# PE takes the FFN's steps in pairs, with four tiles of g instead of three

## The chip, the cores and the metric

The kernel runs on one core of a Trainium2 chip. The metric is the device time of one execution in microseconds (us). An image's period below is one round of the main loop; there are 32 images.

## The reference

For each of 32 images (256 channels, 64 x 64 tokens) the reference does, in this order:

- a layer norm over the channels, and on it a gated maximum of two affine branches, whose coefficients come from the mean over the tokens by a small two-layer network; the result is added to x;
- a second layer norm over the channels, a router's score for each of the 4096 tokens, and the choice of the 2047 best by exact top-k;
- for the chosen tokens a feed-forward network (FFN): 256 -> 1024, gelu (tanh form), 1024 -> 256, weighted by the score, and added to the normalised token;
- the sum of both goes back to where the token was.

All of it is in float32; the kernel computes the FFN's first product from a high and a low part of weights and data (three products, `w_hi*x_hi`, `w_lo*x_hi`, `w_hi*x_lo`), the second one in float32.

## The kernel before

Four images are in work at once. In the period of image b (the code's offsets) the FFN of image b runs, the router and the choice of image b+1, the convolution branch and the second norm of image b+2, and the first norm's statistics of image b+3. The FFN is cut into 4 chunks of 512 tokens with 8 blocks of 128 hidden units each, so a period has 32 steps (`STEPS`). Of step s the text calls the first product **F(s)** (line 557: six matmuls of 128x512 into one of two banks, `h_ps`) and the second product **S(s)** (line 572: four matmuls of 128x256, which the trace shows as eight, since each float32 product goes in two passes). ScalarE's gelu (line 647) turns the bank of F(s) into the tile g of step s, and S(s) reads that tile. S runs `LAG = 2` steps behind F. At each chunk's first S two more matmuls (line 570) set the bias.

The other work is cut into stages, and a table of numbers (`AT`, by `plan`) gives each stage a half step, a slot, on each engine. Slot 2s is step s, slot 2s+1 its second half. Every engine walks through the steps and takes its stages in the table's order; what it must wait for it waits for there, and all behind it on that engine waits too. The stages that matter here, with the slot on PE in a period:

- **XT0 to XT3** (slots 61, 13, 29, 45): transposes the rows of an FFN chunk (`un`, line 448). ScalarE loads and normalises those rows in stage XN (line 633), rounds the transposed bank to `xs_hi` (line 640), and VectorE computes `xs_lo` (line 880).
- **CV0 to CV7** (slots 28, 33, 38, 43, 48, 53, 58, 63): transposes a chunk of tokens (`T`, line 448) into two banks, one for each half of the channels. For each bank ScalarE computes a branch (line 626), VectorE the maximum with the other branch (line 797), which frees the bank, and when both are done VectorE adds them to X (line 803, `s_x2`).
- **N20 to N27** (slots 31, 36, 41, 46, 51, 56, 61, and 2 of the next period): transposes X back (line 448; it waits for both halves of `s_x2`) and computes the router's scores (line 525, sixteen small matmuls in the trace). ScalarE copies the banks to T (line 602).
- **NORM** (slot 20) sums the normalised tokens into two banks (line 477), VectorE copies these sums (line 766), and **SUM** (slot 21) reduces them (line 488).
- TK and RANK, SE: a few small matmuls each for the top-k and the gate.

XT, CV, N2 and NORM share a ring of two banks (`aux_ps`): each half of a stage takes the bank that was used two halves ago, and `bank_of` waits until that one has been read. A stage with two halves that stands right behind another one therefore waits for the other's readers:

```python
def bank_of(p, job, h):
    last = p.bank_before(job + (h,))
    ...
        elif kind == "CV":
            pe.wait_ge(s_max, 2 * CHUNKS * b + 2 * k + i + 1)
```

SyncE issues the loads, also in the table's order. The load of the rows of chunk 3 (RL3) and four loads of tokens (LT4 to LT7) stand behind loads of X (LX6, LX7), which wait for the router's scores of N22 and of N23.

Of the kernel before, what the change touches and what calls it, by code (L numbers as in the profile page):

```python
# [14 lines left out]
P = 128  # L15
DMA = 16
LAG = 2
G_RING = 3
AUX = 2
TURN = 3  # L20
X_RING = 4
# [74 lines left out]
def metaformer_kernel(nc, x, x_tokens, conv_w1, conv_b1, conv_w2, conv_b2, router_w, router_b, ffn_w1, ffn_b1,  # L96
# [11 lines left out]
    STEPS = FCHUNKS * HB  # L108
# [15 lines left out]
    with ctx:  # L124
        def sb(name, shape, dt):
            return ctx.enter_context(nc.sbuf_tensor(name, shape, dt))
# [8 lines left out]
        w2 = sb("w2", [P, HB, C], F32)  # L135
        g = [sb(f"g{r}", [P, CHUNK], F32) for r in range(G_RING)]
        rows = [sb(f"rows{r}", [P, 4, ROW], F32) for r in range(2)]
# [181 lines left out]
        def later(b, least):  # L319

            return type(b) is not int or b >= least

        def tokens(k, n=CHUNK):
            return slice(k * n, (k + 1) * n)

        def g_place(q, s):
            return (q * STEPS + s) % G_RING

# [110 lines left out]
        def _(pe):  # L439
# [108 lines left out]
            def first_product(p, s):  # L548
                h, f, bank = s % HB, s // HB, h_ps[s % 2]
                if h == 0:  # L550
                    pe.wait_ge(s_xslo, 2 * FCHUNKS * p.b + 2 * f + 2)
                if s >= 2 or -1 in p.offsets:
                    pe.wait_ge(s_g, STEPS * p.b + s - 1)
                n = 0
                for half in range(HALVES):
                    for w, v in ((w1_hi, xs_hi), (w1_lo, xs_hi), (w1_hi, xs_lo)):
                        m = nc.tensor.matmul(bank[:], w[:, half, h * P:(h + 1) * P], v[f % 2][:, half, :],  # L557
                                             start=(n == 0), stop=(n == 5))
                        n += 1
                m.then_inc(s_h, 1)  # L560

            def second_product(b, q, s):
                h, f, r = s % HB, s // HB, g_place(q, s)
                pe.wait_ge(s_g, STEPS * b + s + 1)
                for i in range(4):
                    half = i // 2
                    if h == 0 and i % 2 == 0:
                        if later(b, 1) or f > 0:
                            pe.wait_ge(s_y, 2 * (FCHUNKS * b + f) - 1 + half)
                        nc.tensor.matmul(y_ps[half][:], ones_r[:], b2_pair[:], start=True, stop=False,  # L570
                                         skip_group_check=True)
                    m = nc.tensor.matmul(y_ps[half][:, (i % 2) * C:(i % 2 + 1) * C], g[r][:, tokens(i, P)],  # L572
                                         w2[:, h, :], start=False, stop=(h == HB - 1), skip_group_check=True)
                    if h == HB - 1 and i % 2 == 1:
                        m.then_inc(s_mm2, 1)

            def period(p):
                ffn = 0 in p.offsets
                for s in range(STEPS):
                    if ffn:  # L580
                        first_product(p, s)
                    for job in p.jobs("PE", 2 * s):
                        stage(p, job)
                    if s < LAG and -1 in p.offsets:
                        second_product(*p.image(-1), STEPS + s - LAG)
                    if s >= LAG and ffn:
                        second_product(*p.image(0), s - LAG)
                    for job in p.jobs("PE", 2 * s + 1):
                        stage(p, job)

            run(pe, period)

        @block.scalar
# [380 lines left out]
```

## Time and profile before

| | |
|---|---|
| median of 3 runs | 5061.5 us (5058.41 to 5062.65) |
| the profiled execution | 5068.73 us, span 5066.9 us |
| mean granted clock of TensorE | 0.961 of 2.4 GHz |
| TensorE (PE) busy | 4703.5 us, 93% of the span |
| VectorE (DVE) busy | 2967.3 us, 59% |
| ScalarE (ACT) busy | 2222.8 us, 44% |
| GpSimd (POOL) busy | 1528.7 us, 30% |
| chain that ended last | PE 82%, DMA 8%, DVE 4%, ACT 2% |

Busy times are sums of the spans in which an engine had work in it. Matmuls overlap, so their durations are longer than the distance from one's start to the next one's start; in a row of matmuls it is the distance that tells how fast PE goes.

### The profile page before, as it was taken

How to read it: one execution, taken by the hardware profiler on the slowest of the kernel's cores; microseconds unless marked ns; L12 is line 12 of the kernel's file. 1: busy time of each engine (PE TensorE's matmuls, PEld its weight loads, DVE VectorE, ACT ScalarE, POOL GpSimd, SP SyncE). 2: the span in 40 equal slices, each digit the busy share in tenths (PEclk: the TensorE clock that was granted, in tenths of full speed). 3: DMA queues.
4: the chain of work that ended last, by engine and by line, in shares of the span. 5: the costliest groups of instructions: out<-in, count | busy, mean ns of one | idle time of the engine just before them, and what ended most of it. 6: DMA issues, size and time to landing. Idle time of an engine off the chain costs nothing.

```text
span 5066.9 us, 82294 instructions
## 1 busy us (share of the span) xinstructions
PE 4703.5 (93%) x26692; PEld 4017.3 (79%) x26692; DVE 2967.3 (59%) x8879; ACT 2222.8 (44%) x3906; POOL 1528.7 (30%) x1541
## 2 busy tenths in 40 slices
PE   4599999999999999999999999999999999999998
PEld 3588888888888888888888888888788788888877
DVE  4666655566656566655566655566655666565531
ACT  2344444444444444444444444444443444443422
POOL 0222233332233332233332233332233321333331
PEclk9699999999999999999999999999999999999999
DMA  3333343443343443343443343443343433333321
GB/s 126 129 123 121 105 139 116 138 137 119 111 138 115 136 137 122 111 138 118 130 138 121 111 138 109 138 137 113 107 136 122 141 120 110 127 128 120 113 80 38
DMA packets 436244, 615.32 MB, mean 121 GB/s; under 512 B 42560, under 2 KB 314626, under 8 KB 435740
## 3 DMA queue, kind: packets, MB, share of 16 engines
q1 hardware_dynamic: 362012, 473.69, 29.3%
q0 software_dynamic: 73728, 135.56, 7.4%
q8 instruction: 237, 3.88, 0.3%
q14 instruction: 267, 2.19, 0.1%
HBM read 339.41 MB, written 337.64 MB: 134 GB/s over the span
## 4 chain that ended last, share of the span: by engine, by line
PE 82%; DMA 8%; DVE 4%; ACT 2%; issue 2%; SPq 1%; POOL 1%; DVEq 0%; ACTq 0%; POOLq 0%
PE psum L572 30%; PE psum L557 26%; PE psum L448 11%; PE psum L525 9%; DMA rows<-x_table 4%; DMA T<-x_tokens 3%; PE psum L477 2%; PE psum L570 1%; ACT un L633 1%; DVE X L803 1%; DVE branch L797 1%; DVE stats L747 1%; ACT branch L626 1%; PE psum L488 1%; SPq L378 1%
## 5 line engine op out<-in xcount | busy, mean ns | idle before, releaser
L572 PE MATMUL psum<-w,g 128*128 128x256 f32 x8192 | 1991.7, 384 | 0.0
L572 PEld LDWEIGHTS psum<-w,g 128*128 128x128 f32 x8192 | 1547.8, 192 | 231.3
L647 ACT ACTIVATE g<-psum,fb 128x512 f32<-128x512 f32 x1024 | 702.0, 686 | 1947.3 <-PE psum L557 1931.5
L427 POOL DMA_INDIRECT out<-y_out,row_id x512 | 504.5, 985 | 2937.3 <-DVE y_out L893 2810.8
L415 POOL DMA_INDIRECT x_table<-T,index x1024 | 1023.1, 999 | 597.5 <-issue 597.5
L557 PE MATMUL psum<-xs_hi,w_hi 128*128 128x512 f32 x2048 | 979.0, 478 | 0.6 <-issue 0.6
L797 DVE SCALAR_TENSOR_TENSOR branch<-psum,coef,branch 128x512 f32<-128x512 f32 x512 | 363.4, 749 | 987.9 <-ACT branch L626 986.9
L557 PE MATMUL psum<-xs_hi,w_lo 128*128 128x512 f32 x2048 | 833.8, 407 | 0.0
L557 PE MATMUL psum<-xs_lo,w_hi 128*128 128x512 f32 x2048 | 833.2, 407 | 0.0
L609 ACT ACTIVATE T<-T,offset,rstd 128x256 f32<-128x256 f32 x1024 | 528.7, 594 | 0.0
L525 PEld LDWEIGHTS psum<-rw,X 128*128 128x128 f32 x4096 | 512.1, 203 | 0.0
L525 PE MATMUL psum<-rw,X 128*128 128x1 f32 x4096 | 504.8, 253 | 0.0
L747 DVE BATCH_NORM_STATS2 stats<-T 128x6 f32<-128x256 f32 x1024 | 358.3, 412 | 241.9 <-DMA T<-x_tokens 241.5
L557 PEld LDWEIGHTS psum<-xs_lo,w_hi 128*128 128x128 f32 x2048 | 400.0, 195 | 98.3
L626 ACT ACTIVATE branch<-psum,coef 128x512 f32<-128x512 f32 x512 | 370.4, 772 | 218.1 <-PE psum L448 215.9
L557 PEld LDWEIGHTS psum<-xs_hi,w_hi 128*128 128x128 f32 x2048 | 402.2, 196 | 78.1 <-issue 0.8
L557 PEld LDWEIGHTS psum<-xs_hi,w_lo 128*128 128x128 f32 x2048 | 403.0, 197 | 62.4
L754 DVE BATCH_NORM_STATS2 stats<-T 128x6 f32<-128x256 f32 x1024 | 359.9, 412 | 123.1 <-ACT T L602 121.5
L448 PE MATMUL psum<-ident,X 128*128 128x128 f32 x2048 | 298.0, 290 | 122.7 <-DVE X L803 92.9
L602 ACT COPY T<-psum 128x512 f32<-128x512 f32 x512 | 279.1, 587 | 277.3 <-PE psum L448 276.5
L448 PEld LDWEIGHTS psum<-ident,X 128*128 128x128 f32 x2048 | 252.7, 150 | 182.0 <-DVE X L803 61.3
L803 DVE SCALAR_TENSOR_TENSOR X<-branch,coef,X 128x512 f32<-128x512 f32 x512 | 359.9, 745 | 0.0
(112 smaller groups left out, 3577.0 us busy)
## 6 DMA issues: line engine op xcount, KB each, us to landing
T<-x_tokens SPq DMA_DIRECT2D x256, 512.0 KB, 6.4
X<-x SPq DMA_DIRECT2D x256, 512.0 KB, 4.4
out<-T SPq DMA_DIRECT2D x256, 512.0 KB, 3.6
rows<-x_table SPq DMA_DIRECT2D x128, 520.0 KB, 3.8
x_table<-T,index POOLq DMA_INDIRECT x1024
out<-y_out,row_id POOLq DMA_INDIRECT x512, 3.5
T<-ffn_w SPq DMA_DIRECT2D x1, 1024.0 KB, 5.5
w<-ffn_w SPq DMA_DIRECT2D x1, 1024.0 KB, 7.9
```

The lines of the kernel that those rows point to most:

```text
L415: pool.indirect_dma_start(x_table[q], IndirectOffsetOnAxis(ap=index[:, j:j + 1], axis=0), T[q][:, j, :], None, bounds_check=CHOSEN - 1, oo ...
L427: pool.indirect_dma_start(out, IndirectOffsetOnAxis(ap=row_id[r][:, i:i + 1], axis=0), y_out[r][:, i, :], None, bounds_check=ROWS - 1, oob ...
L448: return nc.tensor.matmul(out, src, ident[:], is_transpose=True, skip_group_check=True, **flags)
L525: m = nc.tensor.matmul(gate_ps[:, col:col + 1], X[:, h, tokens(4 * (k % X_RING) + j, P)], rw[:, h:h + 1], start=(h == 0), stop=(h == HALVE ...
L557: m = nc.tensor.matmul(bank[:], w[:, half, h * P:(h + 1) * P], v[f % 2][:, half, :], start=(n == 0), stop=(n == 5))
L572: m = nc.tensor.matmul(y_ps[half][:, (i % 2) * C:(i % 2 + 1) * C], g[r][:, tokens(i, P)], w2[:, h, :], start=False, stop=(h == HB - 1), sk ...
L609: a = nc.scalar.activation(row, row, ACT.Identity, bias=offset1[:, j:j + 1], scale=rstd[0][:, j:j + 1])
L626: nc.scalar.activation(branch[h][:], p.bank(job, h)[:], ACT.Identity, bias=coef[:, h, 3:4], scale=coef[:, h, 2:3]).then_inc(s_branch, 1)
L647: nc.scalar.activation(g[g_place(p.q, s)][:], bank[:], ACT.Gelu_apprx_tanh, bias=fb1[:, h:h + 1]).then_inc(s_g, 1)
L747: ins = nc.vector.bn_stats(stats[0][:, j, :], T[q][:, j, 0:C])
L797: nc.vector.scalar_tensor_tensor(branch[h][:], p.bank(job, h)[:], coef[:, h, 0:1], branch[h][:], ALU.mult, ALU.max).then_inc(s_max, 1)
L803: nc.vector.scalar_tensor_tensor(at, branch[h][:], coef[:, h, 1:2], at, ALU.add, ALU.add).then_inc(s_x2, 1)
```

## The change

PE takes two steps together: F(s) and F(s+1) in a row, then the stages of slots 2s and 2s+1, then S(s-2) and S(s-1) in a row, then the stages of slots 2s+2 and 2s+3. Before, F(s), the stages of slot 2s, S(s-2) and the stages of slot 2s+1 followed each other. F(s+1) now comes ahead of S(s-2), so that one more tile of g is in use, and the ring has four. The order on the other engines stays as it was.

```diff
-G_RING = 3
+G_RING = 4
...
             def period(p):
                 ffn = 0 in p.offsets
-                for s in range(STEPS):
+                for s in range(0, STEPS, 2):
                     if ffn:
                         first_product(p, s)
-                    for job in p.jobs("PE", 2 * s):
+                        first_product(p, s + 1)
+                    for job in p.jobs("PE", 2 * s) + p.jobs("PE", 2 * s + 1):
                         stage(p, job)
-                    if s < LAG and -1 in p.offsets:
-                        second_product(*p.image(-1), STEPS + s - LAG)
-                    if s >= LAG and ffn:
-                        second_product(*p.image(0), s - LAG)
-                    for job in p.jobs("PE", 2 * s + 1):
+                    for n in (s, s + 1):
+                        if s < LAG and -1 in p.offsets:
+                            second_product(*p.image(-1), STEPS + n - LAG)
+                        if s >= LAG and ffn:
+                            second_product(*p.image(0), n - LAG)
+                    for job in p.jobs("PE", 2 * s + 2) + p.jobs("PE", 2 * s + 3):
                         stage(p, job)
```

Two places in PE's order follow. In these rows `ident,T` is a CV stage, `ident,un` an XT stage, `ident,X` with `rw,X` an N2 stage, and L572 `x4` is one S; rows without a matmul set up or make a wait.

The first place is step 14 of a period, with CV0, a top-k count and XT2. Before:

```order
1169 L448 MATMUL psum<-ident,T 128x128 x4
1170 L529 REGISTER_ALU
1171 L530 MATMUL psum<-count,ones_b 128x15
1172 L572 MATMUL psum<-w,g 128x256 x4
1173 L540 REGISTER_ALU
1174 L459 ISA
1175 L448 MATMUL psum<-ident,un 128x128 x4
```

And in the changed kernel:

```order
1124 L448 MATMUL psum<-ident,T 128x128 x4
1125 L529 REGISTER_ALU
1126 L530 MATMUL psum<-count,ones_b 128x15
1127 L540 REGISTER_ALU
1128 L459 ISA
1129 L448 MATMUL psum<-ident,un 128x128 x4
```

The S that stood between CV0 and XT2 has gone behind XT2.

The second place is what stands ahead of N24, in steps 25 (before) and 24 (the pair). Before, with the end of F(25):

```order
1298 L557 MATMUL psum<-xs_hi,w_hi 128x512
1299 L557 MATMUL psum<-xs_hi,w_lo 128x512
1300 L557 MATMUL psum<-xs_lo,w_hi 128x512
1301 L572 MATMUL psum<-w,g 128x256 x4
1302 L513 REGISTER_ALU
1303 L459 REGISTER_ALU
1304 L448 MATMUL psum<-ident,X 128x128 x8
1305 L525 MATMUL psum<-rw,X 128x1 x8
```

And in the changed kernel, with CV4 at its head:

```order
1242 L448 MATMUL psum<-ident,T 128x128 x8
1243 L572 MATMUL psum<-w,g 128x256 x8
1244 L513 REGISTER_ALU
1245 L459 REGISTER_ALU
1246 L448 MATMUL psum<-ident,X 128x128 x8
1247 L525 MATMUL psum<-rw,X 128x1 x8
```

F(25) has gone ahead of CV4, and S(22) and S(23) stand in a row ahead of N24. Between N23 and N24 there were S(21), F(24), CV4, S(22), F(25), S(23); now there are F(24), F(25), CV4, S(22), S(23), since S(21) has gone ahead of N23.

## Rows read from the trace of the kernel before

**Rows 1.** PE's waits, 350 to 4800 us: releaser, total us, times, longest.

```profile
PE psum L448 <- DVE branch L797: 141.1, 30, 6.7
PE psum L448 <- DVE X L803: 40.4, 29, 2.7
PE psum L448 <- DVE xs_lo L880: 28.1, 29, 1.1
```

**Rows 2.** Groups of PE's instructions by line: busy us, mean ns of one.

```profile
L557 PE MATMUL psum<-xs_hi,w_hi 128*128 128x512 f32 x2048 | 979.0, 478 | 0.6 <-issue 0.6
L557 PE MATMUL psum<-xs_hi,w_lo 128*128 128x512 f32 x2048 | 833.8, 407 | 0.0
```

**Rows 3.** PE in order of time, an F, an S, an F: start, us.

```profile
2508.06 0.39 PE L557 MATMUL psum<-xs_lo,w_hi 128*128 128x512 f32 x1
2508.29 1.89 PE L572 MATMUL psum<-w,g 128*128 128x256 f32 x8
2509.83 0.58 PE L557 MATMUL psum<-xs_hi,w_hi 128*128 128x512 f32 x1
2510.25 0.39 PE L557 MATMUL psum<-xs_hi,w_lo 128*128 128x512 f32 x1
2510.48 0.40 PE L557 MATMUL psum<-xs_lo,w_hi 128*128 128x512 f32 x1
```

**Rows 4.** PE in order of time, the last three S of the execution.

```profile
5052.14 5.34 PE L572 MATMUL psum<-w,g 128*128 128x256 f32 x24
```

**Rows 5.** From CV1 on: PE, then ACT, then DVE, in order of time.

```profile
2601.82 1.04 PE L448 MATMUL psum<-ident,T 128*128 128x128 f32 x8
...
2602.45 1.45 ACT L626 ACTIVATE branch<-psum,coef 128x512 f32<-128x512 f32 x2 [1.48 <-PE psum L448]
...
2603.26 1.42 DVE L797 SCALAR_TENSOR_TENSOR branch<-psum,coef,branch 128x512 f32<-128x512 f32 x2 [2.12 <-ACT branch L626]
2604.60 1.41 DVE L803 SCALAR_TENSOR_TENSOR X<-branch,coef,X 128x512 f32<-128x512 f32 x2
```

**Rows 6.** PE in order of time, at the first image: SUM behind NORM.

```profile
173.86 1.05 PE L488 MATMUL psum<-ones_f,sums 128*128 128x1 f32 x8 [0.56 <-DVE sums L766]
```

**Rows 7.** PE in order of time, one period: N22, XT3, S(21), N24, bias, CV5.

```profile
2620.20 1.84 PE L525 MATMUL psum<-rw,X 128*128 128x1 f32 x16
...
2634.75 1.97 PE L448 MATMUL psum<-ident,un 128*128 128x128 f32 x8 [5.48 <-DVE branch L797]
...
2642.19 1.97 PE L572 MATMUL psum<-w,g 128*128 128x256 f32 x8
...
2652.54 1.09 PE L448 MATMUL psum<-ident,X 128*128 128x128 f32 x8 [1.24 <-DVE X L803]
...
2656.66 0.39 PE L570 MATMUL psum<-b_pair,ones_r 128*128 128x512 f32 x1
...
2658.84 1.04 PE L448 MATMUL psum<-ident,T 128*128 128x128 f32 x8
```

**Rows 8.** What came late in that period: ACT's XN3, SyncE's LT4 to LT7, DVE.

```profile
2631.17 2.07 ACT L633 ACTIVATE un<-rows 128x256 f32<-128x256 f32 x4 [6.90 <-DMA rows<-x_table]
...
2643.20 2.66 SPq L338 DMA_DIRECT2D T<-x_tokens  x4
...
2648.38 1.41 DVE L747 BATCH_NORM_STATS2 stats<-T 128x6 f32<-128x256 f32 x4 [6.18 <-DMA T<-x_tokens]
```

**Rows 9.** PE in order of time: N26 and the S behind it; N24 and CV5.

```profile
2524.94 1.25 PE L448 MATMUL psum<-ident,X 128*128 128x128 f32 x8 [0.96 <-DVE xs_lo L880]
...
2530.64 2.04 PE L572 MATMUL psum<-w,g 128*128 128x256 f32 x8
...
3111.24 1.96 PE L448 MATMUL psum<-ident,X 128*128 128x128 f32 x8 [2.73 <-DVE X L803]
...
3122.36 1.04 PE L448 MATMUL psum<-ident,T 128*128 128x128 f32 x8
```

**Rows 10.** Stretches of 3 us behind N26 in two periods; PEclk third from the end.

```profile
2527.00:2530.00 3.00, 3.00 (x13) 2.61 (x14) 2.42 (x13) 0.00 (x0) 0.00 (x0) 0.59 0.00 0
3142.00:3145.00 3.00, 3.00 (x24) 2.87 (x25) 2.31 (x11) 1.14 (x2) 0.00 (x0) 1.00 0.00 0
3145.00:3148.00 3.00, 3.00 (x19) 2.61 (x18) 0.88 (x5) 0.76 (x2) 0.00 (x0) 1.00 0.01 3
```

## The prediction

> **What bounds the kernel now.** PE is busy 93% of the span and carries 82% of the chain that ended last, so the time is the sum of PE's work and PE's waits; a wait that the change adds or takes away on PE counts in full. I read PE's list of waits first. In the steady part there are three kinds, about one of each in a period [rows 1]: XT3 waits 4.7 us (141.1 / 30) for the maximum of CV3, N24 waits 1.4 us (40.4 / 29) for X, and N26 waits 1.0 us for XT0's bank. No wait for a tile of g is among them, so the fourth tile alone buys nothing and is costed at zero.
>
> Then I read PE's order of time for what an alternation of F and S costs. The first matmul of an F behind an S lasts 0.58 us and its neighbours 0.39 and 0.40 [rows 3]; over the kernel that kind of matmul is busy 145 us longer than the next kind (979.0 against 833.8) [rows 2]. That looks like a price of switching. By starts it is none. Three S in a row at the end of the execution, 24 matmuls, last 5.34 us [rows 4], one S of eight lasts 1.89 [rows 3]; the 16 more take 3.45 us, 0.216 each, so an S among S takes 1.725 us. Inside an F the starts lie 0.23 apart (2510.25, 2510.48), and F to S is 0.23 too (2508.06, 2508.29). From the start of S at 2508.29 to the second matmul of the next F at 2510.25 there are 1.96 us: 1.725 for eight matmuls and 0.235 for the ninth. The long matmul was only accepted early and waited for its predecessor. **Switching costs 0**, and pairing gives nothing back there.
>
> Lastly I read what follows each wait, for the clock. After N26's wait of 0.96 us the granted clock falls to half (1.2 GHz; 0.59 as a mean of three us) [rows 10], and N26, an F and the way to the next S take 5.70 us (2524.94 to 2530.64) [rows 9]; the same sequence behind a wait without a fall takes 4.12 us (2652.54 to 2656.66) [rows 7]. A fall there costs 1.6 us.
>
> **The change part by part.** PE's instructions are the same in number and kind: F takes 1.41 us (six times 0.235), S 1.725, a CV stage 0.87 (eight transposes), with these on PE 1:1. What changes is what stands between two stages that wait for each other through ScalarE and VectorE. I went through all such pairs of a period; most get as much cover or more. N27 moves behind S(31), with 6.3 us of F, F, S, S behind CV7; the top-k counts keep at least 2.9 us of cover. Five get less. The chains they wait for come from CV1, with its neighbours idle [rows 5]: the transposes start at 2601.82, VectorE's first maximum ends 2.2 us later (2603.26 plus half of 1.42), the second 2.86 us later, and X is whole 4.2 us later (2604.60 + 1.41); I allow 0.05 us more until PE goes on behind a maximum and 0.1 behind X.
>
> 1. *SUM behind NORM.* S(8) stood between; now SUM follows at once and waits for VectorE's copy. Where the two stand so in the first image, the wait is 0.56 us [rows 6]. **0.55.** Bounds 0 (as before) and 0.56.
> 2. *XT2 behind CV0.* S(12) stood between. XT2's first half needs the first maximum, 2.24 us after CV0's start, and PE is free after 0.90: 1.34 us. Its second half starts when the second maximum is done, at 2.91, 0.23 us after the first half's end. **1.57.** The nearest row is N26 behind XT0, 0.96 [rows 9]; bounds 0.96 and 1.57, and I take the chain worked out.
> 3. *N22 behind CV2.* S(17), F(20) and S(18) stood between, now F(20) and F(21). X is there at 4.19 + 0.1 = 4.3 us, PE at 0.87 + 2.82 = 3.69. **0.6**, bounds 0 and 0.63.
> 4. *N24.* DVE's statistics of LT4 stand ahead of CV4's maximum. LT4 is issued at 2643.20, 1.0 us after N23's end (2642.19, where S(21) starts) [rows 7, 8], behind the load of X that waits for N23's scores. The tokens land, VectorE starts at 2648.38, and N24 goes at 2652.54: 10.35 us after N23's end, whatever PE does meanwhile. PE's cover shrinks by S(21), so the wait grows by **1.73**, from 1.4 to 3.1 us on average. Bounds 1.4 and 1.73.
> 5. *XT0 behind CV6.* XN0 stands behind CV6's branch on ScalarE. The branch ends 2.08 us after CV6's start [rows 5], the four activations of XN take 2.07 [rows 8]: 4.1 us. PE is there at 0.87 + 2.82 = 3.69. **0.4**, bounds 0 and 0.5. N26 behind it waits 0.96 as before.
>
> XT3, the longest wait, stays: its rows are loaded behind N22's scores (N22's small matmuls start at 2620.20, XN3 had idled 6.90 us for the rows, XT3 goes at 2634.75) [rows 7, 8], and between N22 and XT3 PE has two F, two S and CV3 before and after. Sum of the five: 4.85 us a period. The FFN of an image and the convolution of the image two on stand together in 30 periods (32 images less two): **+146 us**.
>
> 6. *The clock at N24.* A wait of 2.73 us at N24 is followed by a fall: from N24 to CV5 it took 11.12 us (3111.24 to 3122.36) [rows 9], without a fall 6.30 (2652.54 to 2658.84) [rows 7], so 4.8 more. In that period the later fall at N26 did not come (1.00 in both stretches) [rows 10], which gives 1.6 back: 3.2 net. With 3.1 us on average the new wait lies nearer to 2.73 than to the 1.24 without a fall, so I charge 3.2 in every period; what such long waits cost already (the longest of 29 is 2.7, the mean 1.4) is 0.3 a period at most if three had it. **2.9 x 30 = +87 us.** Bounds 0 and 4.8 a period.
>
> At XT2 there is a rule that speaks against the change. In the rows, N26's wait is as short as 0.96 us and the clock falls all the same; transposes stand ahead of it and behind it. The Trainium skill (TensorE: Matmul & The Clock Gate, Part 4: PE-mode transpose) says that transposes do not count as busy for the clock in the way matmuls do. By that rule XT2's new wait, with CV0's transposes ahead and XT2's behind, brings a fall of its own; the trace agrees at N26 (0.59), and at XT2 no run shows it yet. The price of one fall of N26's kind is 1.6 us, 48 us in all; I leave it out of the sum, since behind XT2 two S follow and no small matmuls as behind N26, and make it a rival.
>
> Sum: 146 + 87 = 233 us. The profiled execution took 5068.73, 7 us (0.14%) above the median of the three runs; the gain or loss is the same against either, so I set it on the median: 5061.5 + 233 = 5294.5, **5295 us**. About 0.2%, 10 us, is what a measurement of this kernel can tell from no change.
>
> **The rivals.**
> - *Waits without more falls.* The five waits come, the clock does as before: 5061.5 + 146 = 5208. For it: 1.24 us at N24 brought no fall. Against: 2.73 did.
> - *More falls.* At XT2 too (+48: 5343), and N26's fall still comes behind N24's (another +48: 5391).
> - *Faster.* The 0.142 us by which an F's first matmul is longer (145 us over 1024 steps) is a real price; half of the alternations go, 73 us, and the five waits are hidden because VectorE and ScalarE run ahead: 4988. It decides for faster as soon as the waits add up to less than 73 / 30 = 2.4 us a period. Against: the starts in [rows 3, 4], and chains of 2.2 to 4.2 us behind a CV stage [rows 5], which no engine shortens by running ahead, since each link needs the one before it.
> - *Nothing.* Switching costs 0 and the waits hide under work I have not counted: 5062.
>
> **How the numbers follow.** Forecast 0.52, waits alone 0.22, more falls 0.16, faster 0.06, nothing 0.04. So slower 0.90, within 0.2% 0.04, faster 0.06. The range reaches down to waits at their lower bounds (0.96 at XT2, 1.4 at N24 and half of the three others, 0.8: 3.15 us a period, 95 us, 5156) and up to the second case of falls (5391): **5160 to 5400**. It leaves out the last two cases and some of the edges.
>
> **What would show it.** In the profile after: PE's line for XT (line 448 from `un`) waits twice more in a period, 1.6 us behind CV0 and 0.4 behind CV6; line 488 waits 0.5 us for the sums; the waits for X number two in a period, 0.6 and 3.1 us; the mean clock is lower than 0.961. The first matmul of F has half of its long instances (979 falls toward 905) and the time does not follow. Wrong would be: no new waits at these five places, or starts that show S to F dearer than 1.96 us, or a wait for g or for F's bank, which I expect nowhere.

## The result and the profile after

The changed kernel took 5251.6 us (median of 4 runs, 5243.67 to 5264.44), the kernel before 5062.1 us beside it (4 runs, 5058.41 to 5067.57): a ratio of 1.0376 with a 95% interval of 1.0352 to 1.04. It is 190 us slower; forecast were 233, with 5160 to 5400 as the range. The profiled execution of after took 5243.67 us, 8 below its median, and that of before lay 7 above its own, so the two traces differ by only 175 us of span. All that follows explains these 175.

The page's head and the busy times, and the line of the core with its granted clock:

```profile
span 5241.9 us, 82294 instructions
...
PE 4766.9 (91%) x26692; PEld 4046.3 (77%) x26692; DVE 2981.4 (57%) x8879; ACT 2213.3 (42%) x3906; POOL 1523.0 (29%) x1541
```

```profile
core 0: 5241.9 us, clock 0.956
```

PE is busy 63 us longer than before (4766.9 against 4703.5) with the same instructions, and idle for the other 112. The idle part is the new waits. The busy part holds more time at half clock, and short waits inside a stage: XT2's eight transposes last 1.32 us below, against 1.04 where nothing waits. The mean clock hardly shows the loss: 0.956 after 0.961.

PE's waits of the changed kernel, 350 to 5000 us: releaser, total us, times, longest (lines behind 579 stand two higher than before).

```profile
PE psum L448 <- DVE branch L799: 155.2, 59, 6.7
PE psum L448 <- DVE X L805: 103.1, 58, 4.1
PE psum L448 <- DVE xs_lo L882: 29.2, 30, 1.1
PE psum L488 <- DVE sums L768: 15.9, 29, 0.5
PE psum L448 <- ACT un L635: 10.0, 30, 0.3
```

Against [rows 1] two lines are new (the sums, and `un` at XT0), and two have twice as many waits: L799 now holds XT3 and XT2, L805 holds N24 and N22. There is still no wait for a tile of g or for F's bank.

The same groups as in [rows 2]:

```profile
L557 PE MATMUL psum<-xs_hi,w_hi 128*128 128x512 f32 x2048 | 896.2, 438 | 6.4 <-issue 6.4
L557 PE MATMUL psum<-xs_hi,w_lo 128*128 128x512 f32 x2048 | 833.9, 407 | 0.0
```

The long first matmul of an F has lost half of its long instances (979.0 to 896.2 us busy), and the kernel's time went the other way.

PE in order of time, one period of the changed kernel: SUM; CV0, XT2 and the S behind it; N22 and the S behind it; XT3; N24 to CV5; XT0 and N26.

```profile
2520.32 1.05 PE L488 MATMUL psum<-ones_f,sums 128*128 128x1 f32 x8 [0.55 <-DVE sums L768]
...
2535.31 1.04 PE L448 MATMUL psum<-ident,T 128*128 128x128 f32 x8
...
2537.57 1.32 PE L448 MATMUL psum<-ident,un 128*128 128x128 f32 x8 [1.21 <-DVE branch L799]
2538.73 3.62 PE L572 MATMUL psum<-w,g 128*128 128x256 f32 x16
...
2565.84 1.09 PE L448 MATMUL psum<-ident,X 128*128 128x128 f32 x8 [0.49 <-DVE X L805]
2566.77 1.95 PE L525 MATMUL psum<-rw,X 128*128 128x1 f32 x16
2568.58 5.27 PE L572 MATMUL psum<-w,g 128*128 128x256 f32 x16
...
2580.29 1.32 PE L448 MATMUL psum<-ident,un 128*128 128x128 f32 x8 [2.76 <-DVE branch L799]
...
2597.94 1.09 PE L448 MATMUL psum<-ident,X 128*128 128x128 f32 x8 [3.08 <-DVE X L805]
2598.86 3.21 PE L525 MATMUL psum<-rw,X 128*128 128x1 f32 x16
...
2606.62 1.03 PE L448 MATMUL psum<-ident,T 128*128 128x128 f32 x8
...
2624.51 1.09 PE L448 MATMUL psum<-ident,un 128*128 128x128 f32 x8 [0.34 <-ACT un L635]
2626.56 1.25 PE L448 MATMUL psum<-ident,X 128*128 128x128 f32 x8 [0.96 <-DVE xs_lo L882]
```

The two S behind XT2 last 3.62 us, the two behind N22 5.27: the latter ran in part at half clock. The scores behind N24 last 3.21 us instead of 1.84 ([rows 7], same instructions). The windows of the same period, 3 us each, the granted clock third from the end:

```profile
2535.00:2538.00 3.00, 1.79 (x16) 1.45 (x14) 1.24 (x2) 1.45 (x2) 0.00 (x0) 1.00 0.00 0
2538.00:2541.00 3.00, 2.99 (x18) 2.51 (x16) 2.94 (x8) 1.76 (x3) 0.00 (x0) 1.00 0.00 0
...
2568.00:2571.00 3.00, 3.00 (x12) 2.55 (x12) 1.72 (x6) 0.20 (x1) 2.39 (x3) 0.56 0.34 65
...
2598.00:2601.00 3.00, 3.00 (x20) 3.00 (x20) 3.00 (x9) 1.07 (x2) 0.85 (x1) 0.68 0.10 30
2601.00:2604.00 3.00, 3.00 (x11) 2.61 (x11) 1.07 (x4) 0.00 (x0) 2.09 (x4) 0.50 0.12 40
2604.00:2607.00 3.00, 3.00 (x12) 2.33 (x12) 0.00 (x0) 0.69 (x1) 2.39 (x3) 0.68 0.21 74
```

Full speed (2.4 GHz) at XT2, half (1.2 GHz) in part behind N22, and half in the middle of the 9 us behind N24.

A period can be cut at the starts of its stages on PE. The table gives the mean of 29 periods of each trace from one start to the next; where an F or an S changed sides of a cut, it is put back at its distance from start to start (1.41 and 1.725 us, from the prediction).

| from, to | before | after | put back | difference | what the prediction had there |
|---|---|---|---|---|---|
| NORM, CV0 | 18.67 | 19.20 | 0 | +0.53 | SUM 0.55 |
| CV0, N21 | 18.06 | 19.64 | 0 | +1.58 | XT2 1.57 |
| N21, N22 | 11.99 | 10.90 | +1.725 | +0.63 | N22 0.6 |
| N22, XT3 | 14.72 | 14.53 | 0 | -0.19 | XT3 unchanged, 0 |
| XT3, N23 | 4.13 | 5.94 | -2.04 | -0.23 | 0 |
| N23, N24 | 13.35 | 13.02 | +1.725 | +1.40 | N24 1.73 |
| N24, N25 | 12.36 | 16.27 | -1.41 | +2.50 | fall at N24, 4.8 less 0.3 |
| N25, N26 | 13.53 | 12.34 | +1.725 | +0.53 | XT0 0.4 |
| N26, N27 | 12.88 | 14.15 | -2.04 | -0.77 | fall at N26, -1.6 |
| N27, NORM | 32.68 | 32.36 | +0.31 | 0 | 0 |
| a period | 152.37 | 158.37 | 0 | +5.98 | 7.75 |

30 periods of 5.98 are 179 us. Four of the rows need a word. N24's wait itself grew by 1.68 (1.39 to 3.07 on average); the row from N23 shows 1.40, as a tail of a fall behind XT3 (0.28: 6.07 from N23 to CV4 on average, 5.79 at the shortest) ended there before. From N22 to XT3 the way is as long as before, though XT3's wait went from 4.78 to 4.06 us: the clock now falls behind N22 in 8 of 29 periods (2568 to 2571 above), which makes the work in front of XT3 longer by 0.47 and costs nothing, since XT3 would have waited for its rows. The row from XT3 to N23 follows from it: in the same 8 periods no fall comes behind XT3 (4.6 us, clock 1.00), in the other 21 one does (6.5 us on average), and before it came in all 29. N23 itself waits in neither kernel (0.02 us at most). And the row from N26 holds 0.2 us in which PE waited for its own instructions (`L557 <- issue`, 6.4 us in 30 periods, 0.6 before), so that the clock there gave back 0.98.

### The profile page after: what moved, and what is told of

Read it like the earlier page. It is cut to its first block, busy times and chain, and to the rows that moved or that the text cites. A ratio compares the mean times of both kernels' runs of the same rounds, so it can differ in the third digit from the quotient of the medians.

```text
span 5241.9 us, 82294 instructions
## 1 busy us (share of the span) xinstructions
PE 4766.9 (91%) x26692; PEld 4046.3 (77%) x26692; DVE 2981.4 (57%) x8879; ACT 2213.3 (42%) x3906; POOL 1523.0 (29%) x1541
## 4 chain that ended last, share of the span: by engine, by line
PE 77%; DMA 7%; DVE 7%; issue 4%; ACT 3%; SPq 1%; POOL 1%; ACTq 0%; DVEq 0%; POOLq 0%
PE psum L572 30%; PE psum L557 22%; PE psum L448 10%; PE psum L525 9%; DMA rows<-x_table 4%; DMA T<-x_tokens 3%; DVE X L805 2%; PE psum L477 2%; ACT branch L628 2%; DVE branch L799 2%; DVE stats L749 1%; PE psum L570 1%; ACT un L635 1%; PE psum L488 1%; SPq L338 1%
## 5 line engine op out<-in xcount | busy, mean ns | idle before, releaser
L572 PE MATMUL psum<-w,g 128*128 128x256 f32 x8192 | 1941.2, 389 | 0.0
L572 PEld LDWEIGHTS psum<-w,g 128*128 128x128 f32 x8192 | 1572.1, 195 | 217.3
L799 DVE SCALAR_TENSOR_TENSOR branch<-psum,coef,branch 128x512 f32<-128x512 f32 x512 | 363.5, 749 | 1067.8 <-ACT branch L628 1066.8
L557 PE MATMUL psum<-xs_hi,w_hi 128*128 128x512 f32 x2048 | 896.2, 438 | 6.4 <-issue 6.4
L557 PE MATMUL psum<-xs_hi,w_lo 128*128 128x512 f32 x2048 | 833.9, 407 | 0.0
L557 PE MATMUL psum<-xs_lo,w_hi 128*128 128x512 f32 x2048 | 830.2, 405 | 0.0
L525 PEld LDWEIGHTS psum<-rw,X 128*128 128x128 f32 x4096 | 529.4, 209 | 0.0
L525 PE MATMUL psum<-rw,X 128*128 128x1 f32 x4096 | 521.9, 257 | 0.0
L557 PEld LDWEIGHTS psum<-xs_hi,w_hi 128*128 128x128 f32 x2048 | 401.8, 196 | 97.2 <-issue 8.3
L557 PEld LDWEIGHTS psum<-xs_lo,w_hi 128*128 128x128 f32 x2048 | 400.0, 195 | 99.0
L557 PEld LDWEIGHTS psum<-xs_hi,w_lo 128*128 128x128 f32 x2048 | 402.3, 196 | 77.7
L448 PE MATMUL psum<-ident,X 128*128 128x128 f32 x2048 | 292.7, 287 | 185.8 <-DVE X L805 155.9
L448 PEld LDWEIGHTS psum<-ident,X 128*128 128x128 f32 x2048 | 244.9, 147 | 245.4 <-issue 122.7
L635 ACT ACTIVATE un<-rows 128x256 f32<-128x256 f32 x512 | 264.7, 590 | 273.5 <-DMA rows<-x_table 273.5
```

Source lines behind the costliest of these rows:

```text
L448: return nc.tensor.matmul(out, src, ident[:], is_transpose=True, skip_group_check=True, **flags)
L525: m = nc.tensor.matmul(gate_ps[:, col:col + 1], X[:, h, tokens(4 * (k % X_RING) + j, P)], rw[:, h:h + 1], start=(h == 0), stop=(h == HALVE ...
L799: nc.vector.scalar_tensor_tensor(branch[h][:], p.bank(job, h)[:], coef[:, h, 0:1], branch[h][:], ALU.mult, ALU.max).then_inc(s_max, 1)
```

## The experiments

The theory: the loss is the waits of stages that now stand next to each other, and the falls of the clock behind the longest; the order of F and S is free in itself. The rivals: rows of two F and two S have a price (or a gain) of their own, or the wait at N24 alone is all of it. Each kernel was run beside the kernel before on the same chip, which had medians of 5065.7, 5059.5 and 5069.9 us in the three groups of runs. Waits are means of a period over 350 to 4700 us; the lists leave out what is under 0.15 us.

| kernel | median us | ratio to before, 95% interval | clock of the profiled run |
|---|---|---|---|
| ring of four alone | 5068.5 | 1.0003 [0.9986, 1.0019] | 0.962 |
| split pairs | 5249.0 | 1.0365 [1.0342, 1.0389] | 0.939 |
| pairs, LT4 earlier | 5065.9 | 1.0002 [0.9988, 1.0016] | 0.974 |
| before, RL3 earlier | 4884.2 | 0.9648 [0.9621, 0.9674] | 0.972 |
| before, both earlier | 4849.2 | 0.9568 [0.9540, 0.9597] | 0.970 |
| pairs, both earlier | 4901.1 | 0.9682 [0.9666, 0.9698] | 0.978 |
| split pairs, both earlier | 4815.7 | 0.9523 [0.9507, 0.9539] | 0.983 |
| before, both earlier, XT0 earlier | 4789.4 | 0.9461 [0.9445, 0.9476] | 0.985 |
| split pairs, LT4 earlier | 4983.9 | 0.9835 [0.9810, 0.9861] | 0.973 |
| split pairs, both earlier, XT0 earlier | 4773.7 | 0.9419 [0.9395, 0.9443] | 0.989 |

**The ring alone.** The order of before with a fourth tile of g.

```diff
-G_RING = 3
+G_RING = 4
```

> The kernel before with four tiles of g, and nothing else. Theory (the fourth tile is only what lets F(s+1) go ahead of S(s-2)): the same as the kernel before within 0.2% (5052 to 5072 us), waits on PE unchanged. Rival (waits for tiles of g cost something, and the pairing's own cost hides a gain from the ring): faster by 0.5% or more, under 5037 us.

5068.5 us, 1.0003 [0.9986, 1.0019]: no difference. All of the change is the order.

**Split pairs.** F and S still come in pairs, but the stages between the two S stand where they stood; against the changed kernel:

```diff
-                    for job in p.jobs("PE", 2 * s) + p.jobs("PE", 2 * s + 1):
-                        stage(p, job)
                     for n in (s, s + 1):
+                        for job in p.jobs("PE", s + n):
+                            stage(p, job)
```

> The changed kernel, but with the stages of slot 2s+1 between the two S instead of ahead of both: F, F, stages 2s, S, stages 2s+1, S, stages 2s+2 and 2s+3. That puts one S back between NORM and SUM, between CV0 and XT2, ahead of N22 and ahead of XT0, while F still comes in pairs. Theory (the new time is lost cover): the waits at SUM, XT2, N22 and XT0 go to 0 (together 0.53 + 1.58 + 0.63 + 0.53 = 3.3 us a period, 98 us in all), N24 still waits about 3 us, so about 5252 - 98 = 5154 us (5120 to 5190). Rival (a row of two F or two S costs by itself, whatever stands between the stages): the four waits go or stay, but the time stays above 5210.

Four of the five waits did go; these are all the waits for another engine that PE's list has:

```profile
PE psum L448 <- DVE branch L799: 126.8, 28, 6.5
PE psum L448 <- DVE X L805: 86.8, 28, 4.9
PE psum L448 <- DVE xs_lo L882: 27.2, 28, 1.1
```

But the time stayed: 5249.0 us, 95 above what the theory gave. The clock took it (0.939 after 0.956). N24 waits as in the changed kernel (86.8 / 28 = 3.1 us), and what follows it is dearer. In order of time, N24, its scores and CV5 of one period:

```profile
2593.28 1.09 PE L448 MATMUL psum<-ident,X 128*128 128x128 f32 x8 [2.88 <-DVE X L805]
2594.20 3.30 PE L525 MATMUL psum<-rw,X 128*128 128x1 f32 x16
...
2604.15 1.04 PE L448 MATMUL psum<-ident,T 128*128 128x128 f32 x8
```

From N24 to CV5 that is 10.87 us; without a fall the same work takes 7.69 (the split kernel with LT4 earlier, below). Over 29 periods the loss is 3.2 us nine times and 4.2 to 4.8 us twenty times, 4.2 on average. In the changed kernel (7.05 to 10.1 us, 5.51 without a fall) it is 1.6 us four times, about 3 twenty times and 4.1 to 4.6 five times, 3.1 on average. Behind N26 falls came in 25 of 29 periods, in the changed kernel in 7. If half of the time at 1.2 GHz is counted as lost, the clock cost 9.1 us a period here and 6.1 in the changed kernel; the difference, some 90 us in 30 periods, took back nearly all that the waits gave (98). So in this run the expectation failed on the size and the number of falls, not on the waits; the runs with the waits removed had to show whether the order of F and S has a price of its own.

**Pairs with LT4 earlier.** The changed kernel, with the loads of tokens half a step earlier in SyncE's table. By it LT4 goes ahead of the load of X that waits for N23's scores; the only other transfer that changes places is LT0, which goes ahead of one store.

```diff
-AT = dict(LT=-84.5, LTd=2, N1=-80, N1d=2, N1M=-64.5, NORM=-63, NORMd=1.1, SUM=-54, SE=-53.5,
+AT = dict(LT=-85, LTd=2, N1=-80, N1d=2, N1M=-64.5, NORM=-63, NORMd=1.1, SUM=-54, SE=-53.5,
```

> The changed kernel with all loads of tokens (LT) half a step earlier in SyncE's table, so that LT4 stands ahead of LX7, which waits for N23's scores. Theory (N24's wait is the landing of LT4, and the fall of the clock behind it comes from that wait): N24's wait goes from 3.1 to under 0.3 us, the fall between N24 and CV5 goes (3.1 us a period in every period now), that of N26 comes back (0.8 us more than now): 5.4 us a period, about 5252 - 160 = 5090 us (5060 to 5150). Rival 1 (the fall comes from the new order of F and S, not from the wait): the wait goes, N24 to CV5 still takes over 8 us: about 5160. Rival 2 (N24 waits for CV4's branch whatever the loads do): no change, 5250.

5065.9 us, 1.0002 [0.9988, 1.0016]: this edit took back the whole loss. N24 doesn't wait, and the way to CV5 is 5.51 us; VectorE's statistics ahead of it, which sat idle for LT4's tokens for 6.2 us a period in the changed kernel, wait for none:

```profile
2501.23 1.08 PE L448 MATMUL psum<-ident,X 128*128 128x128 f32 x8
2502.15 1.84 PE L525 MATMUL psum<-rw,X 128*128 128x1 f32 x16
...
2506.74 1.04 PE L448 MATMUL psum<-ident,T 128*128 128x128 f32 x8
```

Per period 3.07 us of wait and 3.1 of fall went, 185 us in 30. The four other waits are as they were.

**Before with RL3 earlier.** The order of before; XT3's rows are loaded 2.5 steps earlier, ahead of the load of X that waits for N22's scores.

```diff
-        put("RL", f, SP=t - 4 if f == 0 else t - 5)
+        put("RL", f, SP=t - (4, 5, 5, 7.5)[f])
```

> The kernel before with the load of the rows of chunk 3 (RL3) 2.5 steps earlier in SyncE's table, ahead of LX6, which waits for N22's scores. Theory (XT3, the longest wait of both kernels, 4.8 us in a period, is this load standing behind LX6 in SyncE's queue, and the fall of the clock behind it comes from the wait): XT3's wait goes under 0.5 us, the fall behind it goes (about 2.1 us a period), N24's wait stays: 6.5 us a period, about 5062 - 195 = 4867 us (4830 to 4930). Rival (the transfer itself is slow beside GpSimd's scatter, not late): the wait shrinks by less than half, over 4980 us.

4884.2 us, 0.9648 [0.9621, 0.9674]. XT3's wait of 4.8 us is gone from PE's list in the steady part:

```profile
PE psum L448 <- DVE X L803: 31.8, 25, 2.4
PE psum L448 <- DVE xs_lo L880: 29.6, 32, 1.1
```

This confirms the chain of [rows 7, 8] for XT3: the load behind N22's scores, not PE's order, set it.

**Both loads earlier, in three orders, and XT0 earlier.** With both edits no long wait is left, and the order can be seen by itself. A fourth run moves XT0 ahead of S(28) on PE:

```diff
-        put("XT", f, PE=t - 1.5, ACT=t - 1.5, DVE=t - 1)
+        put("XT", f, PE=t - (2 if f == 0 else 1.5), ACT=t - 1.5, DVE=t - 1)
```

The order of before:

> The order of before, with the loads of XT3's rows and of LT4 both earlier. Theory (a wait of PE and the fall of the clock behind it cost, the order of F and S does not): the waits at XT3 and at N24 both go to under 0.2 us, and of the falls only the one at N26 stays. From the kernel with the rows alone earlier (4884 us) this takes 1.1 us of wait and about 1.2 us of fall a period, some 65 us: 4820 us, between 4800 and 4850. Rival (N24's wait is not LT4's alone, or the load of the rows now delays LT4): N24 still waits over 0.5 us, and the time stays above 4860.

4849.2 us. Both long waits are gone, as the theory had it; the time lies at the upper edge, because a fall came where none was expected: behind N23, in 15 of 29 periods, in 11 of them with PE idle for no more than 0.1 us ahead of N23. PE in order of time, XT3 to S(21); then the windows:

```profile
2240.49 1.04 PE L448 MATMUL psum<-ident,un 128*128 128x128 f32 x8
...
2243.02 1.25 PE L448 MATMUL psum<-ident,X 128*128 128x128 f32 x8
2244.11 1.84 PE L525 MATMUL psum<-rw,X 128*128 128x1 f32 x16
2245.82 3.54 PE L572 MATMUL psum<-w,g 128*128 128x256 f32 x8
```

```profile
2244.00:2247.00 3.00, 3.00 (x22) 2.75 (x21) 2.67 (x8) 0.89 (x2) 2.39 (x3) 0.84 0.14 49
2247.00:2250.00 3.00, 3.00 (x9) 2.37 (x8) 0.04 (x1) 0.00 (x0) 2.08 (x4) 0.59 0.82 253
```

S(21) lasts 3.54 us instead of 1.89. Between XT3 and N23 stands only F(23).

The order in pairs:

> The order in pairs, with both loads earlier. Theory: SUM, XT2, N22 and XT0 wait as in the changed kernel (0.55, 1.2, 0.5 and 0.35 us), N24 and XT3 under 0.3 us; from the changed order with LT4 earlier (5066 us) XT3's 4.8 us and about 1.4 us of fall behind it go, 186 us: 4880 us, between 4850 and 4920. Against the order of before with the same loads it is slower by the four waits, 2.6 us a period, and a fall here and there: 60 to 110 us. Rival (pairs cost nothing but the long wait at N24 that came with them): within 20 us of the order of before with the same loads.

4901.1 us, as the theory gave. The four waits are there:

```profile
PE psum L448 <- DVE branch L799: 35.4, 29, 1.4
...
PE psum L488 <- DVE sums L768: 15.8, 29, 0.5
PE psum L448 <- DVE X L805: 14.0, 29, 0.5
PE psum L448 <- ACT un L635: 10.4, 30, 0.7
```

Against the order of before it loses 52 us, less than the 60 to 110 expected: the order of before has the falls behind N23 (1.07 us a period on average), and the pairs, with two S there, have none. Against the split order, which differs from it only in where the stages stand, it loses 85 us (4901.1 less 4815.7), and with LT4 alone earlier 82 (5065.9 less 4983.9). Most of what the four waits cost shows in that: by the table above 0.53 + 1.58 + 0.63 + 0.53 = 3.27 a period, 98 us in 30. Fewer falls are not what brings the rest back: half of the time at 1.2 GHz is 1.8 us a period in the pairs here and 1.1 in the split order, and with LT4 alone earlier 2.8 in both. But from N27 to NORM the split order is 0.6 us a period longer (33.0 against 32.4 us, in both comparisons), 18 us in 30: the two F behind XT1, with one S between and not two, take 3.13 us for 2.88, and an S ahead of a top-k count 2.06 for 1.73.

The split order:

> F and S in pairs, the stages between the two S where they stood before, and both loads earlier. No long wait is left behind which the clock could fall, so that the price of the order by itself is left. Theory (switching between F and S costs nothing, and what the split order lost by 95 us were falls behind the waits at N24 and XT3): within 20 us of the order of before with the same loads, some 4820 us. Rival 1 (an F's long first matmul is a real price, half of them gone): 73 us faster than that. Rival 2 (rows of two F and two S slow PE by themselves): still 60 us or more slower.

4815.7 us, 33 us less than the order of before with the same loads. This fits none of the three in numbers: it is past the theory's 20 and half of what rival 1 needs. The periods decide. I took the shortest instance of each of the 21 stretches between stages and left the waits out: their sum is 140.9 us in the split order and 140.7 in the order of before (that of the run with XT0 earlier, which has fewest falls). Rival 1 needs 2.4 us a period less, and there is none. The 33 us are waits and falls: none behind N23, where S stands between XT3 and N23 in place of F, and fewer behind N26. Rival 2 falls with the sign. So the split order's own price is 0 within 0.3 us a period, and what it lost in its first run were falls.

XT0 earlier:

> As the order of before with both loads earlier, and XT0 half a step earlier on PE, so that S(28) stands between XT0 and N26. Theory (in a row of two stages the second waits for the first one's readers, and an S between them hides that wait): N26's wait goes from 0.97 us to under 0.2, XT0 waits 0.1 to 0.3 for XN0's rows, and the fall of about 1.6 us behind N26 goes in most periods: 60 to 75 us faster than without this edit, some 4755 us. Rival (XT0 takes over N26's wait and its fall): within 25 us of it.

4789.4 us, 60 less, the least that the theory gave: the falls between N26 and CV7 are gone (8.01 to 5.79 us). XT0 waits longer than the theory had it, 1.2 us on average, so that the waits together give nothing back (N26's 0.97 went) and the gain is the falls': PE's list has `PE psum L448 <- ACT un L633: 51.5, 30, 16.3`, of which the 16.3 stand once, at the end. Yet behind these waits the clock falls in only one period of 29. The longest of the 29, in order of time, with the windows:

```profile
1385.95 1.09 PE L448 MATMUL psum<-ident,un 128*128 128x128 f32 x8 [2.90 <-ACT un L633]
1386.88 1.89 PE L572 MATMUL psum<-w,g 128*128 128x256 f32 x8
```

```profile
1386.00:1389.00 3.00, 3.00 (x20) 2.74 (x21) 1.29 (x2) 1.47 (x3) 0.00 (x0) 1.00 0.02 9
1389.00:1392.00 3.00, 3.00 (x26) 2.87 (x25) 2.07 (x10) 1.07 (x2) 0.00 (x0) 1.00 0.03 5
```

Here 2.90 us of wait ahead of an XT and an S leave the clock at 2.4 GHz; 2.88 us ahead of an N2 stage, above, halved it. The one fall came behind a wait of 2.64 us at the same place (0.84 from XT0 to CV7), so the place alone doesn't decide.

**The split order, with the edit of LT4 alone.** This undoes the wait behind which the split order had lost its time.

> The split order (F, F, stages, S, stages, S, stages) with LT4's load one half step earlier and XT3's rows as before. Theory (what the split order lost were larger falls behind the wait at N24): that wait goes from 3.1 us to under 0.1, the way from N24 to CV5 from 11.9 to 7.7 us, together 220 us; a part may come back behind N26. 5249 less 220 is 5030 us, between 5010 and 5065, and so below the order of before. Rival (this order makes a fall dearer wherever one comes): the falls move on to XT3 and N26, and it stays above 5080.

4983.9 us, below the range, so that the theory holds and more: N24 doesn't wait, the way to CV5 is 7.69 us in place of 11.89 (with the wait 7.33 a period, 220 us), and behind N26 the falls went too, from 25 of 29 periods to 3 (6.20 to 4.74 us from N26 to CV7, 44 us). 264 us together, 265 measured. In this order the falls behind N26 had hung on those behind N24.

**The split order with all three edits.**

> The split order with both loads earlier, and XT0 ahead of S(28), N26 behind it. Theory: N26's wait of 0.97 us and the falls of 1.4 us on average behind N26 and CV7 go, 2.4 us a period; XT0 waits up to 1.2 us for its rows, since CV6, S(26) and S(27) are now its only cover. From 4816 us 40 to 70 us less: 4760 us, between 4740 and 4790, and with that no slower than the order of before with the same three edits (4789 us). Rival (XT0's wait takes all of it): within 15 us of 4816.

4773.7 us, 0.9419 [0.9395, 0.9443], the shortest of all runs, and shorter than before and after. Beside the order of before with the same edits (0.9461 [0.9445, 0.9476]) it is 15 us, from different groups of runs: pairs are no loss where the stages keep their S between them, and hardly a gain.

## Why the prediction held, and where it missed

- *Switching costs 0.* Held. Half of the alternations went and the sum of the shortest stretches stayed (140.9 against 140.7 us). In the changed kernel itself the row from N27 to NORM, where nine F and nine S alternated before and no new wait stands, came out at 0. The 83 us that line 557 lost were only the early acceptance that the prediction read from [rows 3, 4]. The rival of 4988 us rested on them.
- *The fourth tile costs nothing.* Held (1.0003 [0.9986, 1.0019]).
- *The five waits.* Held one by one: SUM 0.53 for 0.55, XT2 1.58 for 1.57, N22 0.63 for 0.6, N24 1.68 for 1.73, XT0 0.53 for 0.4. Their sum is 4.95 for 4.85 us a period. The chain read off CV1 with idle neighbours [rows 5] was good to 0.13 us. (By the same rows the first maximum lies at 2.15 + 0.05 = 2.20 us and not at 2.24; XT2's 1.57 stands, as it hangs on the second one.) The cause at N24, LT4 behind N23's scores, is shown by the run with that load ahead of the waiting one.
- *XT3 stays.* Held to 0.2 us for the way, 14.72 and 14.53 us from N22 to XT3, though the wait in it shrank by 0.7 as falls moved ahead of it. With the 0.23 behind XT3 this is 0.42 a period less than forecast.
- *The clock at N24.* The falls came in every period (four of 1.6 us, twenty of about 3, five of over 4), but the term was mis-sized. The prediction took 4.8 us from the one period of [rows 9]; measured are 3.1 on average, 2.50 more than before. In return N26 gave back 0.98 and not 1.6 (falls in 7 of 29 periods, before in 21). With the 0.28 that went behind N23 the clock costs 2.50 - 0.28 - 0.98 = 1.24 us a period, 37 us for the 87 forecast. The granted clock over all 29 periods says the same: half of the time at 1.2 GHz is 4.8 us a period before and 6.1 after.
- *More falls at XT2.* Did not come. By the rule of the Trainium skill (TensorE: Matmul & The Clock Gate, Part 4: PE-mode transpose) that transposes don't count as busy in the same way, XT2's wait between two rows of transposes would have cost a fall. The trace has 1.00 at 2535 to 2541, and no period of 29 falls there. What the trace shows is that XT2, with 1.2 us of wait and two S right behind it, kept the clock in every period, and that N24 and N26, with their one-column scores behind them, lost it in 29 and in 7.

The step that failed is thus the size of the clock term: 2.9 us a period was charged net, 1.24 came. A single instance, one of the three large ones (4.7 to 4.9 us) among the six falls that stood at N24 before, had been taken for the mean, and it had been priced beside an N26 that had no fall at all. The rest cancels in part: 0.42 less at XT3 and N23, 0.10 more in the waits, 0.21 more for issue. 7.75 - 1.66 - 0.42 + 0.10 + 0.21 = 5.98, as in the table.

What stays open: what sets whether a fall comes, and whether it costs 1.6, 3.2 or 4.8 us. Behind the same wait at N24 the split order lost one such step more than the pairs in most periods; the two differ there only in that S(24) stands ahead of CV5 or behind it, and in what ran some 15 us earlier.

## What to carry to other kernels

An order in which two dependent stages stand next to each other pays for every chain through the other engines that the work between them had hidden; read that chain once where its neighbours are idle, and subtract what now stands between. Before asking what an order on PE costs, look at what its longest waits wait for: here two loads that stood behind waiting loads in a queue were worth 210 us (4849.2 against 5059.5), more than any order. And when a wait moves, its fall of the clock moves separately; charge the mean of several instances, not one of the largest.

## What the runs showed of the hardware

- Falls to 1.2 GHz don't need a long wait. With N23 behind XT3 and a single F they came in 15 of 29 periods, in 11 of them with PE idle for no more than 0.1 us ahead of N23 (2244 to 2250 above, 0.84 and 0.59), while waits of 0.6 to 1.15 us there passed without one in three periods.
- A wait of the same length can have a fall behind it or none: 2.90 us ahead of XT0 and an S, clock 1.00; 2.88 us ahead of N24's transposes and one-column matmuls, 0.72, 0.50 and 0.64 over the next 9 us:

```profile
2593.00:2596.00 3.00, 2.72 (x18) 2.73 (x18) 3.00 (x10) 1.07 (x2) 0.00 (x0) 0.72 0.33 115
2596.00:2599.00 3.00, 3.00 (x12) 2.71 (x12) 1.41 (x5) 0.00 (x0) 2.15 (x3) 0.50 0.06 20
2599.00:2602.00 3.00, 3.00 (x10) 2.35 (x10) 0.00 (x0) 0.69 (x1) 2.39 (x3) 0.64 0.19 65
```

  Ahead of XT0 (both loads and XT0 earlier) one of seven waits of 2.0 to 2.9 us had a fall behind it; ahead of N24 in the changed kernel all 29 had, at 2.5 to 4.1 us. XT3's waits in the changed kernel had one in all 21 periods in which they lasted 3.6 us or more, though two S stand behind XT3, and in none of the 8 in which they lasted 2.0 to 2.8 us, where the clock had fallen behind N22 just before. That the work behind a wait decides is not shown: the work ahead of it differs from place to place as well.

- What falls cost comes in steps of about 1.6 us, and one fall can bring the next: taking N24's away in the split order took N26's away as well (25 periods to 3), while in the pairs N26's came back in part when N24's went (6.73 to 6.97 us from N26 to CV7).
